# Loading and centring the first cross-attention's weights inside the self-attention before it

**Profiler page.** One profiled execution on the slowest core, in us unless ns is written; L12 is line 12 of the kernel. 1 busy time (PEld: TensorE's weight loads), 2 busy tenths in 40 slices (PEclk: granted clock), 3 DMA queues, 4 the chain that ended last, 5 costly groups with the idle time before them and its releaser, 6 DMA issues. The chain is left out here.

```text
span 2377.8 us, 39694 instructions
## 1 busy us (share of the span) xinstructions
PE 2052.3 (86%) x14900; PEld 1744.8 (73%) x14900; DVE 1618.6 (68%) x3657; ACT 1220.5 (51%) x3142; POOL 769.4 (32%) x824
## 2 busy tenths in 40 slices
PE   6999999379999997799978779999999999985865
PEld 5899988267777776577758678898988988883321
DVE  3677777546777676588865655567677676774788
ACT  3656655256666666243433334455555554443675
POOL 1222223476666664244430111111111112220024
PEclk8999999689999998899999989999999999997978
DMA  4111121200000000431101041134233322100001
GB/s 164 54 55 48 48 72 63 80 5 6 6 6 6 6 1 1 170 123 37 32 10 45 1 142 63 66 113 146 98 115 130 120 80 85 54 28 36 20 34 53
DMA packets 51781, 143.87 MB, mean 61 GB/s; under 512 B 4604, under 2 KB 15869, under 8 KB 46728
## 3 DMA queue, kind: packets, MB, share of 16 engines
q1 hardware_dynamic: 51592, 141.34, 16.8%
HBM read 111.95 MB, written 29.36 MB: 59 GB/s over the span
## 5 line engine op out<-in xcount | busy, mean ns | idle before, releaser
L2032 POOL TENSOR_TENSOR x_probs<-x_probs,x_total 128x512 f32<-128x512 f32 x128 | 133.2, 1040 | 588.3 <-DVE x_total L2002 588.1
L1953 ACT ACTIVATE x_probs<-x_probs,x_nmax 128x256 f32<-128x256 f32 x256 | 128.3, 502 | 259.3 <-DVE x_nmax L1992 259.3
L140 DVE TENSOR_TENSOR x_probsT_lo<-banks,x_probsT_hi 128x512 fp32r<-128x512 f32 x256 | 167.8, 681 | 52.6 <-ACT x_probsT_hi L134 52.2
L134 ACT ACTIVATE x_probsT_hi<-banks 128x512 fp32r<-128x512 f32 x256 | 145.0, 604 | 106.2 <-PE banks L1887 83.5
L597 PE MATMUL banks<-x_turned,x_wq_hi 128*128 128x256 f32 x1024 | 185.6, 282 | 9.7 <-DVE x_turned L140 9.7
L597 PE MATMUL banks<-x_probsT_hi,x_V_hi 128*128 128x256 f32 x512 | 152.4, 298 | 33.7 <-DVE x_probsT_lo L140 33.7
L597 PEld LDWEIGHTS banks<-x_turned,x_wq_hi 128*128 128x128 f32 x1024 | 157.3, 190 | 11.0 <-DVE x_turned L140 11.0
L902 POOL TENSOR_TENSOR x_probs<-x_probs,x_total 128x960 f32<-128x960 f32 (+1 forms) x128 | 131.7, 1050 | 94.1 <-DVE x_total L1054 94.1
L589 POOL TENSOR_TENSOR a_probs<-a_probs,a_total 128x512 f32<-128x512 f32 (+1 forms) x64 | 94.9, 1493 | 174.8 <-DVE a_total L559 174.8
L1011 ACT ACTIVATE x_probs<-banks,x_nmax 128x240 f32<-128x240 f32 x256 | 114.9, 470 | 67.1 <-DVE x_nmax L1042 67.1
L597 PE MATMUL banks<-x_probsT_hi,x_V_lo 128*128 128x256 f32 x512 | 148.0, 289 | 0.0
(11 more groups left out here) (454 smaller groups left out, 7043.4 us busy)
## 6 DMA issues: line engine op xcount, KB each, us to landing
x_turned<-x_parked SPq DMA_DIRECT2D x24, 1536.0 KB, 6.5
x_parked<-x_turned SPq DMA_DIRECT2D x8, 1536.0 KB, 5.8
x_raw_q<-in_L_xattn_Wq_dram SPq DMA_DIRECT2D x5, 1024.0 KB, 5.3
x_raw_o<-in_L_xattn_Wo_dram SPq DMA_DIRECT2D x5, 1024.0 KB, 9.1
x_all<-in_x_dram SPq DMA_DIRECT2D x2, 2048.0 KB, 18.0
a_sign_raw<-in_L_ffn_W_g_dram SPq DMA_DIRECT2D x8, 512.0 KB, 3.9
f_parked<-a_sign_turned SPq DMA_DIRECT2D x16, 256.0 KB, 2.4
a_sign_raw<-in_L_ffn_W_u_dram SPq DMA_DIRECT2D x8, 512.0 KB, 3.7
```

The costliest lines, as they stand in the source:

```text
L134: return eng.activation(out, in_, ACT.Copy, scale=scale)
L140: return eng.tensor_tensor(out, in_, high.bitcast(F32), ALU.subtract)
L1953: ins = eng.activation(probs[t][r][:, j, :], probs[t][r][:, j, :], ACT.Exp, bias=nmax[:, t, r, j:j + 1], accum_out=total[:, t, r, j:j + 1])
L2032: eng.tensor_tensor(probs[t][r][:, :, :], probs[t][r][:, :, :], total[:, t, r, :].unsqueeze(2).to_broadcast([P, 2, S]), ALU.mult).then_inc ...
```

**Starting point.**

- median of 3 runs: 2379.73 us (2378.51 to 2380.13)
- the profiled execution: 2379.84 us, of which the traced span is 2377.8 us
- granted TensorE clock, mean: 0.945 of full speed
- busy shares of the span: PE 86%, DVE 68%, ACT 51%, POOL 32%
- the stages' place in the span: self-attention to 439.7 us, preparation to 472.3 us, cross-attention's main block from there

**Task.**

```python
kv_dca = (y_dca @ Wkv_dca + bkv_dca).reshape(b, DCA, 2, H, HD)     # last 16 context rows, own weights
k_dca, v_dca = _ln(kv_dca[:, :, 0], kn_dca_w, kn_dca_b), kv_dca[:, :, 1]
q = _ln((x @ Wq + bq).reshape(b, s1, H, HD), qn_w, qn_b)           # H = 16 heads of HD = 32
kv = jnp.concatenate([y_main @ Wk + bk, y_main @ Wv + bv], axis=-1).reshape(b, s2, H, 2 * HD)
k, v = _ln(kv[..., :HD], kn_w, kn_b), kv[..., HD:]
ctx = _attn(q, k, v) + _attn(q, k_dca, v_dca)                      # softmax attention, per head
x = _layernorm(x + ctx @ Wo + bo)
```

**Modification.** A new class `EarlyWeights` holds the cross-attention's raw weights and biases. Its raw space of [P, 4, 2048] lies over the self-attention's wq and wk (high and low, `borrowed`), its low parts have space of their own, and the loads are issued in four parts within the self-attention's last batch. Six centring steps stand in the self-attention's tail on DVE, two in the preparation block. The keys' and queries' high parts are made in the preparation block; the queries' low part, and both parts of the values and Wo, behind xt jobs of the main block's front. The raw Wk and Wv, which were loaded in whole rows, are loaded as a key part and a value part in runs of 32 floats (128 bytes). The norm columns, the bias rows and Wo are among the early loads; the context tile's load stays at the start of the preparation block. The causal mask tile is half as wide.

In the diff `load_queries` also loads the eight bias rows, with a DMA for each, and `load_rest` the 24 norm columns; `centre` takes the bias rows as its job 0, Wq as 1, the keys' part as 2, the keys of Wkv_dca as 3. The three waits that PE gains in the main block for batch 0 are Q_LOW ahead of q, V_LOW ahead of v and O_LOW ahead of out. `later` lists the values, the values of Wkv_dca, and Wo.

```diff
+class EarlyWeights:
+    Q, O, K, V, DK, DV = range(6)
...
+        self.lent, self.raw_space, self.low_space = passing("lent", F32R), passing("raw", F32), sb("early_low", [P, 4, KD * D], F32R)
...
+    def load_queries(self, eng):
+        eng.dma_start(self.raw(self.Q), a["Wq"].rearrange("(k p) n -> p k n", p=P)).then_inc(self.got_q, 16)
...
+    def load_context_part(self, eng, n, got):
+        two = int(n == self.V)
+        for half, name in enumerate(("Wk", "Wv")):
+            src = self.a[name].rearrange("(k p) (h two d) -> p k h two d", p=P, two=2, d=self.HD)
+            for k in range(KC):
+                dst = self.raw(n)[:, k, half * (D // 2):(half + 1) * (D // 2)]
+                eng.dma_start(dst.rearrange("p (h d) -> p h d", d=self.HD), src[:, k, :, two, :]).then_inc(got, 16)
+    def load_last_rows_part(self, eng):
+        for n, columns in ((self.DK, slice(0, D)), (self.DV, slice(D, 2 * D))):
+            eng.dma_start(self.raw(n), self.a["Wkv_dca"][:, columns].rearrange("(k p) n -> p k n", p=P)).then_inc(self.got_d, 16)
+    def load_rest(self, eng):
+        self.load_context_part(eng, self.V, self.got_v)
+        eng.dma_start(self.raw(self.O), self.a["Wo"].rearrange("(k p) n -> p k n", p=P)).then_inc(self.got_o, 16)
...
+    def centre(self, eng, means, step):
+        job, part = ((step // 2, step % 2) if step < 4 else (2, step - 4) if step < 6 else (3, step - 6))
...
+        if part == 0:
+            eng.wait_ge(got, count)
+            eng.tensor_reduce(m, v, AX.X, ALU.add).then_inc(self.centred, 1)
+        else:
...
+            eng.tensor_scalar(m, m, -1.0 / self.HD, None, ALU.mult).then_inc(self.centred, 1)
...
+            eng.tensor_tensor(v, v, m.unsqueeze(2).to_broadcast([rows, n, self.HD]), ALU.add).then_inc(self.centred, 1)
@@ self_attention_0 @@
+    for n, after in ((0, ("pt", 0, 3, 0)), (1, ("centre", 0, 0)), (2, ("pt", 0, 3, 1)), (3, ("av", 0, 3)), (4, ("out", 0, 0)), (5, ("centre", 0, 4))):
+        tail.insert(tail.index(after) + 1, ("centre", 0, n))
...
-        w_q, w_k, w_v, w_o = w = [pair(n, [P, KD, D]) for n in ("wq", "wk", "wv", "wo")]
+        w_q, w_k, w_v, w_o = w = [early.borrowed(0), early.borrowed(1), pair("wv", [P, KD, D]), pair("wo", [P, KD, D])]
@@ self_attention_0, sync @@
+                if (kind, b.c, *a) == ("q", B - 1, 1):
+                    eng.wait_ge(full, max(plan.done("full", b, n, 1) for n in "qk"))
+                    early.load_queries(eng)
+                if (kind, b.c, *a) == ("sload", B - 1, 2):
+                    early.load_context_part(eng, early.K, early.got_k)
+                if (kind, b.c, *a) == ("sstore", B - 1, 1):
+                    early.load_last_rows_part(eng)
+                if (kind, b.c, *a) == ("sstore", B - 1, 2):
+                    early.load_rest(eng)
@@ cross_attention_0, the first block @@
                 @block.sync
                 def _(eng):
...
                     load_context(eng, Batch(0))
+                    eng.wait_ge(signs.stored, 16 * 3 * signs.PIECES)
                     eng.wait_ge(cleared, 1)
-                    eng.wait_ge(low_w, 4)
+                    eng.wait_ge(low_w, 1)
                     eng.dma_start(bias[NB:2 * NB, :].bitcast(F32), low_rows[:, :].bitcast(F32)).then_inc(stacked, 16)
                     eng.wait_ge(stacked, 16)
...
                 @block.vector
                 def _(eng):
...
+                    eng.wait_ge(high_w, 1)
+                    split_low(eng, low_rows[:, :], early.rows[:, :], bias[0:NB, :]).then_inc(low_w, 1)
+                    for step in range(6, early.CENTRING):
+                        early.centre(eng, means, step)
+                    for n, kind, w in ((2, early.K, w_k), (4, early.DK, w_dk)):
+                        eng.wait_ge(high_w, n)
+                        split_low(eng, w[1], raw(kind), w[0][:, :, :]).then_inc(low_w, 1)
...
                 @block.scalar
                 def _(eng):
...
+                    eng.wait_ge(cleared, 1)
...
+                    split_high(eng, bias[0:NB, :], early.rows[:, :]).then_inc(high_w, 1)
+                    for kind, job, w in ((early.K, 2, w_k), (early.Q, 1, w_q), (early.DK, 3, w_dk)):
+                        eng.wait_ge(early.centred, DONE * (job + 1))
+                        split_high(eng, w[0][:, :, :], raw(kind)).then_inc(high_w, 1)
...
-                    split_low(eng, blocks(w_v[1]), kv[:, :, 1, :], blocks(w_v[0])).then_inc(low_p, 1)
...
-                    split_low(eng, w_dv[1][:, :, :], rd[:, :, D:2 * D], w_dv[0][:, :, :]).then_inc(low_p, 1)
...
-                    split_low(eng, w_o[1][:, :, :], ro[:, :, :], w_o[0][:, :, :]).then_inc(low_p, 1)
@@ cross_attention_0, the main block @@
+                    if b.c == 0:
+                        eng.wait_ge(low_w, Q_LOW)
...
+                if (kind, b.c, *a) == ("xt", 1, 1):
+                    for (which, w), (got, count) in zip(later, ((early.got_v, 16 * 2 * KC), (early.got_d, 32), (early.got_o, 16))):
+                        eng.wait_ge(got, count)
+                        split_high(eng, w[0][:, :, :], early.raw(which)).then_inc(high_w, 1)
...
+                if (kind, b.c, *a) == ("xt", 0, 1):
+                    eng.wait_ge(high_w, Q_HIGH)
+                    split_low(eng, w_q[1], early.raw(early.Q), w_q[0][:, :, :]).then_inc(low_w, 1)
+                if (kind, b.c, *a) == ("xt", 1, 1):
+                    for n, (which, w) in enumerate(later):
+                        eng.wait_ge(high_w, LATER_HIGH + n)
+                        split_low(eng, w[1], early.raw(which), w[0][:, :, :]).then_inc(low_w, 1)
@@ Chip and make_constants @@
-        self.causal = self.sb("causal", [P, 2, P], BF16)
+        self.causal = self.sb("causal", [P, P], BF16)
```

More of the change, by code:

```diff
@@ L276, in self_attention_0 @@
+def self_attention_0(nc, g, x, wq, wk, wv, wo, signs, early):
     H, HD = 16, 32
@@ L442, in do @@
                     for r in range(G4):
-                        eng.matmul(banks[:, r, qt * P:keys], g.ident16[:, :], g.causal[:, 0, :], start=True, stop=False,
+                        eng.matmul(banks[:, r, qt * P:keys], g.ident16[:, :], g.causal[:, :], start=True, stop=False,
                                    skip_group_check=True)
@@ L535, in do @@
                     split_low(eng, lo, src, hi, SCALE if kind == "q" else 1.0).then_inc(low, 1)
+                if kind == "centre":
+                    early.centre(eng, probs[0][:, 0, :], *a)
                 if kind == "stake":
@@ L598, in sum_products, with cross_attention_0 @@
     return ins
-def cross_attention_0(nc, g, ctx, a):
+def cross_attention_0(nc, g, ctx, early, signs):
     H, HD, NDCA = 16, 32, 16
@@ L666, in pair, with weights @@
             return sb(name + "_hi", shape, F32R), sb(name + "_lo", shape, F32R)
-        w_q, w_o = pair("wq", [P, KD, D]), pair("wo", [P, KD, D])
-        w_k, w_v, w_dk, w_dv = (pair(n, [P, KC, D]) for n in ("wk", "wv", "wdk", "wdv"))
-        NB = 6
+        def weights(n, name, tiles):
+            return sb(name + "_hi", [P, tiles, D], F32R), early.low(n)
+        w_q, w_o = weights(early.Q, "wq", KD), weights(early.O, "wo", KD)
+        w_k, w_v, w_dk, w_dv = (weights(n, name, KC) for n, name in (
+            (early.K, "wk"), (early.V, "wv"), (early.DK, "wdk"), (early.DV, "wdv")))
+        NB = early.ROWS
         ROW_Q, ROW_K, ROW_DK, ROW_V, ROW_DV, ROW_O = range(NB)
+        later = ((early.V, w_v), (early.DV, w_dv), (early.O, w_o))
+        Q_HIGH, LATER_HIGH = 3, 5
+        Q_LOW, V_LOW, O_LOW = 4, 6, 7
         bias = sb("bias", [P, D], F32R)
@@ L676, in cross_attention_0 @@
         select = {n: sb("select_" + n, [P, P], F32R) for n in regions}
-        norms = sb("norms", [P, 6])
+        norms = early.norms
         norms_q = sb("norms_q", [P, 2])
@@ L688, in cross_attention_0 @@
         with ExitStack() as raws:
-            def raw(name, shape):
-                return raws.enter_context(nc.sbuf_tensor("x0_raw_" + name, shape, F32))
-            rq, ro = raw("q", [P, KD, D]), raw("o", [P, KD, D])
-            rkv, rd = raw("kv", [P, KC, 2 * D]), raw("d", [P, KC, 2 * D])
-            rb, means = raw("b", [NB, D]), raw("means", [P, 160])
             low_rows = raws.enter_context(nc.sbuf_tensor("x0_low_rows", [NB, D], F32R))
-            got_q, got_kv, got_d, got_rows, got_o, got_norms = (g.sem(f"x0_{n}_loaded") for n in ("q", "kv", "d", "rows", "o", "norms"))
-            centred, high_w, low_w, low_p = (g.sem("x0_w_" + n) for n in ("centred", "high", "low", "low_by_pool"))
+            means = raws.enter_context(nc.sbuf_tensor("x0_means", [P, 160], F32))
+            high_w, low_w = (g.sem("x0_w_" + n) for n in ("high", "low"))
             cleared, filled, scaled, stacked = (g.sem("x0_" + n) for n in ("bias_cleared", "constants", "norms_scaled", "bias_stacked"))
-            kv = rkv[:, :, :].rearrange("p k (h two d) -> p (k h) two d", two=2, d=HD)
-            tiles = "(k p) n -> p k n"
-            def heads(t):
```

(15 more changed lines are left out.)

116 lines of the change are left out of this document (58 added, 58 removed).

**Predicted.** DVE, behind one load, was taken to bound the preparation stretch in which PE idles 36.34 us. Gap with tail -24.5, front +2.4, causal tile -0.3: -22.4 from 2379.84 gives 2357.4 us, whole range 2353.8 to 2361.8.

**Effect.** The edit saved 1.1% of the run time.

Four executions of the changed kernel took 2350.38 us in the median (2346.96 to 2358.80), beside 2379.82 us for the kernel before: a ratio of 0.9891, 95% interval 0.9873 to 0.9909. The forecast was 2357.4 us, and its whole range ended at 2353.8, so the kernel gained some 7 us more than the forecast, and more than its range allowed. The profiled execution took 2350.39 us, of which 2348.4 are the span.

What follows compares the result with a forecast made beforehand.

Steps and rivals of the forecast that it cites:

- The gap: PE's idle between self-attention and cross-attention: early loads and centring let PE start at 447.8 instead of 472.31, -24.5 us.
- The tail: End of the self-attention: six centring steps on DVE fit its idle, delaying the last residual by only 0.35 us.
- The queue: SP's loads in batch 7: the sign store lands at 408 to 409.5, ahead of ACT's copy at 410.28.
- the rival of the choked queue: Short runs delay the sign store and ACT stalls 1 to 4.3 us at 410.28: 2358.4 to 2361.7 us, chance 0.16.
- the drain: Queue time of the keys' part in 128-byte runs: 8 us taken, between bounds of 1.8 and 14.3.
- Late centring: Without DVE's idle gaps in the self-attention's tail, the six centring steps would cost some 8.7 us.
- V's clearing: In the front, POOL's write-only clearing of V costs Wq's low part on DVE nothing; +1.1 us if it held it.
- two DVE instructions back to back keep the port: In the front, DVE's late low parts delay POOL's multiply, kl and ql, costing +2.4 us; multiply stretched to about 2.7.
- The step by which the root isn't blocked: In the front, DVE's low parts don't collide with POOL's root; if it held the port throughout, +4.4 us, chance 0.1.
- The causal tile: Half the elements of two POOL instructions ahead of the first load: -0.3 us, between 0 and -0.5.
- The rest of the kernel keeps its work and order, so it should move as a block: Stretches outside the edited places keep their lengths and only shift in time: no change in size.

Runs made afterwards that it cites:

- experiment 5: Changed kernel with the keys' part loaded three times, eight more DMAs in 128-byte runs ahead of the sign store: 2350.75 us, ratio 0.9879.
- experiment 6: Changed kernel with loads still early but the six centring steps moved from the self-attention's tail to the head of the preparation block: 2360.46 us.
- experiment 7: Changed kernel, late high and low parts spread over the front, four kernels: 2355.20, 2357.02, 2355.60 and, with POOL filling `select` before clearing yT and ydT, 2351.81 us.
- experiment 1: Kernel before, with only the self-attention's wq and wk moved into one tile on the right side of SBUF: 2375.52 us against 2379.77, ratio 0.9978.

**Why the prediction was right in its place and too small in its size.**

**Right, step by step.** The gap: -24.66 measured, -24.5 forecast. The tail: +0.30 against +0.35, with no load late for a centring step. The queue: ACT's copy without a wait, and the rival of the choked queue fell with experiment 5; the drain that it rests on is 3.9 us, not 8. Late centring (experiment 6) showed that the tail hides 7.2 us, where I had 8.7 less 0.35. V's clearing cost Wq's low part nothing.

**Off in size.** The step "two DVE instructions back to back keep the port", from which the multiply was to take 2.7 us, failed: it took 1.20. POOL got in between, and what it lost it lost later: kl 1.0 us, the first two ql together 1.4, of which 1.0 fell into POOL's idle ahead of them (0.52 us instead of the 1.50 of the earlier trace rows). From the start of the last root to the first score product it is 9.71 us against 8.06; the other 0.2 us lie ahead of that root. Sum +1.85 in the profiled executions, against +2.4. In the further traces of the two kernels the front took 26.98 and 27.06 us before and 29.28 after, so the price is 1.5 to 2.6 us, and these traces don't part it from 2.4. The step by which the root isn't blocked held here, but for a reason I had not seen: what counts is the root's start (experiment 7). The rule of the Trainium skill ("SBUF — State Buffer", Who interferes with whom) that the second engine blocks until the first is done holds for the first moment of the root, and the runs disagree with it for the rest. The causal tile: the first high part of x starts at 29.10 and 28.86 us in two traces of after, at 29.18, 28.91 and 28.78 in three of before; the 0.3 can't be seen.

**The term that was missing: the self-attention's pitch.** The step that failed is "The rest of the kernel keeps its work and order, so it should move as a block": it took wq's and wk's new place in SBUF to be free. It gave some 3 us, shown alone by experiment 1 (in the timing 4.0 us in the mean, with a standard error of 1.5). With -3.1 for it and +1.85 in the front, the sum is -24.66 + 1.85 - 3.1 = -25.9, so 2353.9 us by my own method. No row of the trace before prices a place; a bound for it belonged in the range.

**The rest is the granted clock, and not the change.** The profiled execution of before had a long main block, that of after a short one. Over all executions that I have, the kernel before took 2379.7 us in the mean (57 executions, 2371.87 to 2386.76), the changed one 2353.1 (10 executions): -26.6, with a standard error of 1.7 (from spreads of 4.1 and 5.1 us). That is the -25.9 of the sum. The median of the first four lies at 2350.4 because three of them had a mean granted clock of 0.955 and more; the forecast's 2357.4 lies between the two groups, near 2350 and near 2360. The base of my sum was sound, since 2379.84 lies within 0.2 us of the mean of the 57. Its parts are less steady than the sum: another trace of before had the short main block (456.18) and still took 2380.34 us, with 2.5 us more in the self-attention and 5.6 more behind the main block. What the range lacked is a term for this spread. The three executions that I had seen lay within 1.6 us, the 57 lie within 15.

**What stays open.** What sends an execution to a higher or lower granted clock isn't settled. Nor does the time alone tell the main block's length: two kernels of experiment 7 took 2352.39 and 2352.52 us in their profiled executions, with main blocks of 460.70 and 462.83. Seven of ten executions of the changed kernel were under 2353 us, but only three of sixteen of the first three kernels of experiment 7, whose front was no longer than 0.7 us over the changed one's, and four of six of the last. That the edits shift the chance of a high clock is possible; these numbers are too few to show it.

**What to carry to other kernels.**

When a preparation stretch is moved under the stage before it, its price is read well from timelines, one engine's chain at a time; do it for each engine that is in the stretch, since the one left over (here POOL, blocked at the SBUF port) becomes the bound. Treat a tensor that changes its place in SBUF as an edit of every instruction that reads it. And before a difference of some us in an untouched stretch is credited to a change, read its granted clock and profile both kernels again: 7 us here came and went with the same program.

**What the runs showed of the hardware.**

- fp32r products with the same shapes ran at 120 ns a product, and at 114 ns once their weights lay in one tile on the other side of SBUF and xT had moved up (22 steps in 2.64 and 2.50 us). Which of these moves does it, and why, isn't known; the trace names no wait.
- A GpSimd root of 128x16 (2.89 us) is stretched by a DVE two-input instruction that holds the port at its start (3.83 to 5.04 us), and not by one that begins 0.7 us or more behind its start (2.89 to 2.92). In the fourteen traces four of 448 such roots had one at their start, and only these four took more than 2.95 us.
- Between two back-to-back DVE instructions POOL can get the port; it did at 468.99. In the kernel before, by the 6.45 us that `x_wo_lo` took, it did not at 463.5. In rows of short POOL instructions it is POOL that waits longer: three `select` instructions took 2.86 and 3.90 us instead of 0.90, while DVE's lost 0.1 to 0.2 each.
- Loads in runs of 128 bytes: 512 KB every 3.9 us, 2.2 times the 1.8 us that the rows of long runs give by bytes.
- The same 2928 PE instructions of the main block took 455.5 or 463.3 us, at granted clocks of 0.96 or 0.93 of 2.4 GHz, in two executions of one program; in the other traces the length goes with the clock too (459.4 at 0.95, 460.7 at 0.94).
